# Routing by token lists, with row adds by DMA, in a Mamba and mixture-of-experts block

### What does this kernel compute?

```python
xn = _layernorm(x)                                    # x: (2, 2048, 256)
# Mamba branch: d_in 512, state 16 per channel
x_, res = split(xn @ W_in)
x_conv = silu(causal_conv_4_taps(x_) + conv_b)
delta, Bm, Cm = split(x_conv @ W_x, [64, 80])
delta = softplus(delta @ W_dt + b_dt)
state = exp(delta * A) * state + delta * Bm * x_conv  # along the tokens, for each channel and state
y = (state * Cm).sum(states) + x_conv * D
mamba = (y * silu(res)) @ W_out
# experts: 15 of width 256, the 3 best of each token, and a shared one of width 512
topk_w, topk_idx = top_k(softmax(xn @ gate_w.T), 3)
topk_w = topk_w / topk_w.sum()
h = xn @ fc1_w.T + fc1_b; xh, g = split(h)
yexp = (gelu(g) * xh * geglu_mult) @ fc2_w.T + fc2_b
ffn = sum over the 3 experts of topk_w * yexp  +  shared_expert(xn)
return x + mamba + ffn
```

### What does the change do?

The slots hold no rows any more. For every choice, an entry of two numbers (token number plus one, and weight) is scattered into a small table; the table is loaded once, turned by TensorE, and becomes lists of token numbers and weights. Each tile gathers its rows from the normalized rows in memory. An array of sums begins as a copy of the input; shared outputs, projected Mamba outputs and weighted expert rows are added to it by DMAs that add at their destination, each issued by GpSimd after it has waited for the one before. At the end the array is copied to the output. Two of the shared expert's chunks run ahead of the scan loop and six in its first steps. Pairs of expert tiles begin at unit 53 and then every 6.5 units, 62 tiles in all. The fc2 weights are scaled once, ahead of the loop. In two of eight units GpSimd adds the two products, and TensorE sums one operand in place of two. ScalarE loads a table set that holds both exp and log ahead of their use.

```diff
+    NTILE = (TOPK * T + E * (ST - 1)) // ST
+    NTILE += NTILE % 2
+    NPAIR = NTILE // 2
...
+    w2_dram = dram("expert_fc2_scaled", [E, P, NF * DM])
+    slot_table = dram("slot_table", [LH * P, 2])
+    acc = dram("sums", [T + NST * P, DM])
...
+        FIRST = 53
+        begun = {FIRST + 13 * k // 2: k for k in range(NPAIR)}
+        SHARED = range(2, NC)
+        PAIRED = (2, 5)
+
+        users = [["F0", "F3"], ["F1", "X0"], ["F2", "D0"], []]
...
+            for e in range(W2R):
+                load_fc2(e)
+            for c in range(NC):
+                store_rows(c)
+            for e in range(E):
+                sp.wait_ge(s_w2m, e + 1)
+                sp.dma_start(w2_dram[e], w2st[e % W2R][:, 0:NF * DM]).then_inc(s_w2s[e % W2R], 16)
+                if e + W2R < E:
+                    load_fc2(e + W2R)
+            for lo in range(0, T, T // 4):
+                sp.dma_start(acc[lo:lo + T // 4, :], xr_rows[lo:lo + T // 4, :]).then_inc(s_acc, 16)
+            sp.dma_start(acc[T:T + NST * P, :], xr_rows[0:NST * P, :]).then_inc(s_acc, 16)
...
+            for i in range(2):
+                sp.wait_ge(s_ya[i], added(NTILE - 2 + i))
+                sp.wait_ge(s_pa[i], NC * 16)
+            for lo in range(0, T, T // 8):
+                sp.dma_start(out_rows[lo:lo + T // 8, :], acc[lo:lo + T // 8, :]).then_inc(s_out, 16)
+            sp.wait_ge(s_out, 8 * 16)
...
+            def shared_in(kind, q, e, first):
+
+                if q >= 2:
+                    pe.wait_ge(s_xS, (q - 1) * 16)
+                for f in range(NF):
+                    name = f"{kind}{q}{e}{f}"
+                    opened(pe, name)
+                    for m in range(KM):
+                        mm = pe.matmul(bank(name)[:, :], w1[e][:, m, (first + f) * P:(first + f + 1) * P],
+                                       (xnT[q] if q < 2 else xnS)[:, m, :], start=(m == 0), stop=(m == KM - 1))
+                    mm.then_inc(fill(name), 1)
+
+            def shared_out(q):
+
+                for f in range(NF):
+                    emptied(pe, f"SE{q}1{f}")
+                for half in range(2):
+                    name = f"SO{q}{half}"
+                    opened(pe, name)
+                    for t in range(NST):
+                        tok = (half * NST + t) * P
+                        for e in range(2):
                             for f in range(NF):
+                                mm = pe.matmul(bank(name)[:, t * DM:(t + 1) * DM], act[e][:, f, tok:tok + P],
+                                               w2[e][:, f, :], start=(e == 0 and f == 0), stop=(e == 1 and f == NF - 1))
+                    mm.then_inc(fill(name), 1)
 
             def in_project(name, c, block):
...
             def sum_states(unit):
 
                 pe.wait_ge(s_hC, unit + 1)
-                for i in range(NS):
+                for i in range(1 if unit % NG in PAIRED else NS):
                     mm = pe.matmul(ya[:, :], ident[:, :], hC[unit % HCR][:, i, :], start=False,
                                    stop=False, skip_group_check=True)
                 mm.then_inc(s_ns, 1)
...
+            pe.wait_ge(s_wsm, 2)
+            for q in range(2):
+                for e in range(2):
+                    shared_in("SG", q, e, NF)
+                    shared_in("SE", q, e, 0)
+                if q == 0:
+                    rank()
+                shared_out(q)
...
+                    unit = s * NG + j
+                    if j == 0 and s + 1 in SHARED and s > 0:
+                        shared_in("SE", s + 1, 1, 0)
+                    k = begun.get(unit)
+                    if k is not None:
+                        turn_rows(2 * k)
...
+                    k = begun.get(unit - 3)
+                    if k is not None:
+                        expert_in(f"E{2 * k}", 2 * k, 0)
+                        expert_in(f"E{2 * k + 1}", 2 * k + 1, 0)
+                    k = begun.get(unit - 5)
+                    if k is not None:
+                        expert_out(2 * k)
+                        expert_out(2 * k + 1)
...
             def copy_out(t):
 
                 name = f"O{t}"
                 filled(sa, name)
                 if t >= 2:
-                    sa.wait_ge(s_mys[t % 2], (t // 2) * NST * 16)
-                sa.activation(ys[t % 2][:, :, :], bank(name)[:, :].rearrange("p (t d) -> p t d", d=DM), ACT.Copy)\
+                    sa.wait_ge(s_ya[t % 2], added(t - 2))
+                else:
+                    sa.wait_ge(s_ya[t % 2], NC * 16)
+                for r in range(NST):
+                    e = sa.activation(ys[t % 2][:, r, :], bank(name)[:, r * DM:(r + 1) * DM], ACT.Copy,
+                                      scale=share[:, t * NST + r:t * NST + r + 1])
+                e.then_inc(free(name), 1)
...
-            gp.wait_ge(s_zf, (NC + 1) * 16)
...
-                            gp.indirect_dma_start(x_slots[:, :],
-                                                  bass.IndirectOffsetOnAxis(ix[j][:, k * NT + t:k * NT + t + 1], 0),
-                                                  stage[j][:, t, :], None).then_inc(s_sc[j], 16)
...
+            def enter(i):
+
+                k, ct = divmod(i, NC * NT)
+                if ct == 0:
                     gp.wait_ge(s_slot, k + 1)
+                c, t = divmod(ct, NT)
+                col = c * TOPK * NT + k * NT + t
+                gp.indirect_dma_start(slot_table[:, :], bass.IndirectOffsetOnAxis(slot[:, col:col + 1], 0),
+                                      entry[:, col, :], None).then_inc(s_sc, 16)
+
+            def gather(t):
+
                 if t >= 2:
+                    emptied(gp, f"T{t - 2}")
                 for r in range(NST):
+                    col = t * NST + r
+                    gp.indirect_dma_start(xs[t % 2][:, r, :], None, xn_rows[:, :],
+                                          bass.IndirectOffsetOnAxis(gidx[:, col:col + 1], 0)).then_inc(s_mx[t % 2], 16)
+
+            before = [(s_acc, 5 * 16)]
+
+            def after_others(*done):
+
+                for signal, count in before:
+                    gp.wait_ge(signal, count)
+                before[:] = done
+
+            def add_shared(q):
+
+                for half in range(2):
+                    emptied(gp, f"SO{q}{half}")
+                after_others(*((s_ya[i], (q + 1) * 16) for i in range(2)))
+                for half in range(2):
+                    lo = q * TC + half * ST
+                    gp.dma_start(acc[lo:lo + ST, :].rearrange("(t p) d -> p t d", p=P), ys[half][:, :, :],
+                                 accum_op=ALU.add).then_inc(s_ya[half], 16)
+
+            def add_projected(c, half):
+
+                emptied(gp, f"P{2 * c + half}")
+                after_others((s_pa[half], (c + 1) * 16))
+                lo = c * TC + half * ST
+                gp.dma_start(acc[lo:lo + ST, :].rearrange("(t p) d -> p t d", p=P), pst[half][:, :, :],
+                             accum_op=ALU.add).then_inc(s_pa[half], 16)
+
+            def add_rows(t):
 
                 emptied(gp, f"O{t}")
+                after_others((s_ya[t % 2], added(t)))
                 for r in range(NST):
+                    col = t * NST + r
+                    gp.indirect_dma_start(acc[:, :], bass.IndirectOffsetOnAxis(sidx[:, col:col + 1], 0),
+                                          ys[t % 2][:, r, :], None, compute_op=ALU.add).then_inc(s_ya[t % 2], 16)
+
...
+            EARLY, PER = 12, 3
+            gp.wait_ge(s_zf, 16)
             exp_and_log(0)
+            for i in range(EARLY):
+                enter(i)
+            for q in range(2):
+                add_shared(q)
+            entered = EARLY
             for s in range(NSTEP):
...
+                    for i in range(entered, min(entered + PER, NSEL)):
+                        enter(i)
+                    entered = min(entered + PER, NSEL)
+                    k = begun.get(unit - 7)
+                    if k is not None:
+                        add_rows(2 * k)
+                    k = begun.get(unit - 8)
+                    if k is not None:
+                        add_rows(2 * k + 1)
+                    k = begun.get(unit + 4)
+                    if k is not None:
+                        if k == 0:
+                            gp.wait_ge(s_ix, 1)
+                            gp.wait_ge(s_xns, NC * 16)
+                            filled(gp, f"SE{NC - 1}10")
+                            filled(gp, f"SE{NC - 1}11")
+                        gather(2 * k)
+                    k = begun.get(unit + 3)
+                    if k is not None:
+                        gather(2 * k + 1)
+                    if j == 3:
+                        if s + 1 in SHARED and s > 0:
+                            add_shared(s + 1)
+                        if s + 1 < NSTEP:
+                            exp_and_log(s + 1)
+                    if j == 5 and d == 0 and c > 0:
+                        add_projected(c - 1, 0)
```

(190 more changed lines are left out.)

958 lines of the change are left out of this document (371 added, 587 removed).

### Where does the old version spend its time?

One profiled execution on the slowest core, in us unless ns is written; L12 is line 12 of the kernel. 1 busy time (PEld: TensorE's weight loads), 2 busy tenths in 40 slices (PEclk: granted clock), 3 DMA queues, 4 the chain that ended last, 5 costly groups with the idle time before them and its releaser, 6 DMA issues.

```text
span 1620.3 us, 17588 instructions
## 1 busy us (share of the span) xinstructions
PE 1332.3 (82%) x4292; PEld 768.0 (47%) x4292; DVE 1251.0 (77%) x1691; ACT 1042.8 (64%) x1746; POOL 909.5 (56%) x704
## 2 busy tenths in 40 slices
PE   2695995047989989998999899899989998999910
PEld 1353553014545645654565465556545654565510
DVE  6072221028999999999999999999999999999746
ACT  1210110038989798888778897988888798978400
POOL 0000576605667766666676667667667766777700
PEclk9797998567999999999999999999999999999965
DMA  9999655218658655865676586558657755775478
GB/s 320 278 165 191 200 165 172 88 38 295 201 188 304 225 170 191 305 218 180 240 264 197 190 295 214 181 188 306 226 180 260 256 188 179 287 228 206 143 246 285
DMA packets 151213, 350.45 MB, mean 216 GB/s; under 512 B 15232, under 2 KB 77584, under 8 KB 150992
## 3 DMA queue, kind: packets, MB, share of 16 engines
q1 hardware_dynamic: 108608, 281.91, 52.3%
q10 hardware_dynamic: 30608, 33.89, 9.3%
q0 software_dynamic: 11904, 33.62, 5.6%
HBM read 277.16 MB, written 63.82 MB: 210 GB/s over the span
## 4 chain that ended last, share of the span: by engine, by line
PE 30%; ACT 26%; issue 15%; another core or an unknown queue 10%; DVE 9%; POOL 5%; DMA 4%; DVEq 0%; SPq 0%; POOLq 0%; ACTq 0%
PE ya L665 10%; PE fh L711 7%; ACT scanbuf L916 6%; POOL slot_inputs L1075 4%; ACT L916 4%; DVE scanbuf L1330 4%; PE fh L689 4%; PE fh L639 2%; ACT L849 2%; DVE fh L1342 2%; PE fh L628 2%; PE fh L724 2%; DMA out<-xa 1%; ACT fh L839 1%
## 5 line engine op out<-in xcount | busy, mean ns | idle before, releaser
L1122 POOL TENSOR_TENSOR scanbuf<-scanbuf 128x1024 f32<-128x1024 f32 x256 | 603.4, 2360 | 308.4 <-DVE scanbuf L1330 181.3
L665 PE MATMUL ya<-scanbuf,ident 128*128 128x512 f32 x1024 | 476.3, 596 | 15.4 <-POOL scanbuf L1122 15.3
L1330 DVE TENSOR_TENSOR_SCAN scanbuf<-scanbuf,state,db 128x512 f32<-128x512 f32 x384 | 477.6, 1268 | 0.0
L916 ACT ACTIVATE scanbuf<-delta,am 128x512 f32<-128x512 f32 x512 | 340.7, 714 | 120.8 <-DVE scanbuf L1330 118.6
L1312 DVE TENSOR_TENSOR db<-du,bbuf 128x512 f32<-128x512 f32 x512 | 329.2, 684 | 2.2 <-DMA bbuf<-bc_rows 2.2
L665 PEld LDWEIGHTS ya<-scanbuf,ident 128*128 128x128 f32 x1024 | 190.0, 190 | 221.9 <-issue 189.3
L711 PE MATMUL fh<-xsT,wp 128*128 128x256 f32 x1024 | 239.2, 387 | 28.7 <-ACT xsT L934 15.2
L711 PEld LDWEIGHTS fh<-xsT,wp 128*128 128x128 f32 x1024 | 193.0, 192 | 99.1 <-issue 74.8
L628 PE MATMUL fh<-xnT,win 128*128 128x512 f32 x256 | 125.1, 614 | 65.0 <-DMA slot_inputs<-scanbuf,ix 63.7
L1342 DVE SCALAR_TENSOR_TENSOR fh<-xr,cw,fh 128x512 f32<-128x512 f32 x96 | 71.6, 746 | 105.2 <-ACT fh L839 104.9
L1330 DVE TENSOR_TENSOR_SCAN scanbuf<-scanbuf,db 128x512 f32<-128x512 f32 x128 | 151.4, 1207 | 0.0
(11 more groups left out here) (145 smaller groups left out, 1532.4 us busy)
## 6 DMA issues: line engine op xcount, KB each, us to landing
scanbuf<-bc_rows SPq DMA_DIRECT2D x256, 512.0 KB, 4.4
wp<-in_packs SPq DMA_DIRECT2D x64, 514.0 KB, 5.4
bbuf<-bc_rows SPq DMA_DIRECT2D x64, 512.0 KB, 7.8
xs<-slot_inputs SPq DMA_DIRECT2D x64, 257.0 KB, 4.6
wp<-in_packs SPq DMA_DIRECT2D x64, 257.0 KB, 4.3
scanbuf<-expert_outputs ACTq DMA_DIRECT2D x24, 512.0 KB, 6.6
slot_inputs<-zero ACTq DMA_DIRECT2D x1, 11565.0 KB, 88.3
xnT<-xn_transposed SPq DMA_DIRECT2D x16, 512.0 KB, 6.4
```

Source lines behind the costliest of these rows:

```text
L665: mm = pe.matmul(ya[:, :], ident[:, :], hC[unit % HCR][:, i, :], start=False, stop=False, skip_group_check=True)
L916: e = sa.activation(dA[unit % DAR][:, i, :], delta[s % 2][:, :], ACT.Exp, scale=am[:, at:at + 1])
L1122: gp.tensor_tensor(hC[unit % HCR], h[unit % HR], Cb[unit % CRING], ALU.mult).then_inc(s_hC, 1)
L1330: dv.tensor_tensor_scan(h[unit % HR][:, i, :], dA[unit % DAR][:, i, :], db[:, i * TC:(i + 1) * TC], initial, ALU.mult, ALU.add).then_inc(s ...
```

### How fast was the old version?

| what | value |
|---|---|
| median of 3 runs | 1617.15 us (1614.04 to 1624.31) |
| the profiled execution's own time | 1622.11 us |
| its span | 1620.3 us |
| busy: PE, DVE, ACT, POOL | 1332.3, 1251.0, 1042.8, 909.5 us |
| mean granted TensorE clock | 0.933 |
| DMA, mean over the span | 216 GB/s |

### What did the forecast say?

The loop was taken as bound by TensorE and VectorE together, with GpSimd the limit in the first 28 units. Front 160, loop 1263 and tail 45 us summed to 1468; predicted 1465 us, range 1410 to 1530 us.

### Did it help?

New time over old: 1.0085, so slower.

The changed kernel takes 1632.32 us (median of 7 runs, 1626.72 to 1633.86) against 1617.15 us: the ratio is 1.0085, with a 95% interval of 1.0059 to 1.0112. Slower by just under 1%, where 9% less was forecast.

The account below looks back on a forecast made before the run.

Parts of the forecast that it names:

- The front and the tail: Before the loop: 160 us to the first scan, 213 us saved; after it: some 80 us shrinks to about 45.
- The early steps: First six loop steps: table entries make GpSimd the limit at about 6.2 us a unit for 28 units; about 285 us.
- the pace of the other 208 units: Later 26 loop steps: denser tiles add 2.9 us of TensorE a step, less 1.9; 37.6 us each, 978 us.
- The way to the other side: Loop: adds waiting in GpSimd's queue could make 5.8 us a unit, 1690 us whole; within 1% 0.02, slower 0.03.
- Adding the two products on GpSimd: Scan loop: two sums dropped from TensorE, claimed to take 1.9 us a step off it.

### Why was the prediction wrong?

**The cause.** The changed kernel is slower because the scan loop is set by GpSimd's in-order queue. The queue makes the C product of every unit, and for each tile the change put two gathers by list and two adds by list, with waits for landed adds, into it, where two plain scatters of 1.0 us stood before. In the last 208 units, which hold the expert tiles, a unit took 5.47 us, against 4.5 us before and 4.7 us forecast. With the waits between adds gone, expert rows written rather than added, and the tiles' rows loaded from SyncE's queue, the kernel took 1504 us, 115 us less than the 1619 us worked out for the changed kernel on that chip, and 6.4% less than the kernel before (interval 6.0 to 6.8%). (It leaves out the adding of expert rows, the choice of rows and the sum of its arrays at the end; the tiles, their matmuls and their bytes stay.)

**The front and the tail were forecast well, in their parts too.** The zeroing of the slots and the wait for row scatters were to go, and they did: the first scan starts at 143.2 us in place of 372.8 (160 was forecast). 44 us follow the last scan (45 forecast, 90 before).

**The early steps were near.** The forecast let the table entries make GpSimd the limit at about 6.2 us a unit and set 285 us for the first 48 units. They took 305 us. The profile of the changed kernel between 200 and 300 us shows GpSimd solid:

```profile
L1077 POOL DMA_INDIRECT slot_table<-entry,slot x42 | 41.3, 984 | 10.8 <-issue 9.9 <-PE ya L587 0.9
L1170 POOL TENSOR_TENSOR scanbuf<-scanbuf 128x1024 f32<-128x1024 f32 x15 | 37.5, 2500 | 0.3
```

Each entry takes 0.98 us and 0.3 us more until the next, and the 15 products wait 0.3 us in all. The 28 units with entries took 183 us, 6.5 us each; with the two products no longer added on GpSimd they took 6.2 us each. The 20 units behind them took 122 us, 6.1 us each, where 285 - 28 x 6.2 us left them 5.6 us. In every run here they took 6.0 to 6.2 us, so nothing taken off GpSimd's queue sped them up, and what holds them stays open.

**The step that failed is the pace of the other 208 units.** It was taken from TensorE's work alone (4.7 us a unit, 978 us in all); measured were 1138 us, 5.47 us a unit. GpSimd's load had been summed for the early units and not for these. The sum that was left out, by the changed kernel's own timeline:

```profile
903.09 1.63 POOL L1121 DMA_INDIRECT sums<-ys,sidx  x1 [0.16 <-issue]
905.02 1.57 POOL L1121 DMA_INDIRECT sums<-ys,sidx  x1 [0.30 <-issue]
906.05 1.84 POOL L1068 TENSOR_TENSOR spe<-spe,spl 128x512 f32<-128x512 f32 x1
907.28 2.94 POOL L1170 TENSOR_TENSOR scanbuf<-scanbuf 128x1024 f32<-128x1024 f32 x1
912.69 1.58 POOL L1121 DMA_INDIRECT sums<-ys,sidx  x1 [2.47 <-DMA sums<-ys,sidx]
914.57 1.57 POOL L1121 DMA_INDIRECT sums<-ys,sidx  x1 [0.31 <-issue]
915.57 2.96 POOL L1170 TENSOR_TENSOR scanbuf<-scanbuf 128x1024 f32<-128x1024 f32 x1
918.70 1.01 POOL L1086 DMA_INDIRECT xsbuf<-xn_rows,gidx  x1 [0.17 <-DMA sums<-ys,sidx]
920.01 0.99 POOL L1086 DMA_INDIRECT xsbuf<-xn_rows,gidx  x1 [0.30 <-DVE scanbuf L1231]
```

An add takes about 1.89 us of the queue and a gather 1.3 us, with the gaps. A pair of tiles, in 6.5 units, is then 4 x 1.89 + 4 x 1.3 + 6.5 x 2.52 (product and gap) + 1.6 x 1.4 (adding two products) + about 1.6 for the softplus additions and the projected sums: 33 us, or 5.1 us a unit. That alone is 93% of the measured 5.47 us. The other 0.4 us is about what the waits come to: in 146 units from 600 us on GpSimd waited 30.9 us for landed adds ahead of the row adds (one of 2.47 us stands in the rows above), and 35 us ahead of the products for VectorE and TensorE.

**The way to the other side was named and underrated.** The prediction named this very mechanism, each add waiting in GpSimd's queue for the one before, with gathers and adds beside the products, at 5.8 us a unit throughout, and left 5 chances in 100 that the time would not fall by over 1%. It gave no sum for the 5.8 us, and the price that it named doesn't reach them: with gathers and adds at 1.0 us each and 0.3 us between, the sum above comes to 30.6 us a pair, 4.7 us a unit. That is level with the 4.7 us of TensorE, so the count would have shown a queue with nothing to spare, and not yet the loss. The adds' 1.59 us, which no row of the kernel before shows, bring it to 5.1 us, and the waits to 5.47 us. The 5.8 us were thus too high, and a chance of 5 in 100 too low for two limits this close.

**What each part costs.** Alone, each against 1619 us: no waits between adds 67 us less; plain writes for adds 60 us; rows loaded by SyncE 51 us; the two products no longer added on GpSimd 26 us, although TensorE then does more. The first three together give 115 us, less than their sum of 178, since other limits come next. The order of the expert stages is one: GeLU one unit sooner changed nothing in the full kernel (1617 us, ratio 1.0082 against 1.0085), and took 18 us more off with GpSimd relieved (1485 us). TensorE's own work, 91% busy with the three taken off, is likely another; that is argued. In the kernel of 1485 us, which leaves out the same things, the stages were 141.5, 303, 997 and 42 us, where 160, 285, 978 and 45 us were forecast: the other 208 units took 4.8 us each, near the 4.7 us of TensorE's work, and the early units cost as much too much as the front saved. So the pace forecast from TensorE's work was nearly right, and GpSimd's load was the term that was missing. Its ratio of 0.9251 would give 1496 us on the chip of the first result, 31 us above the forecast of 1465 us.

**Adding the two products on GpSimd was a loss.** It was forecast as 1.9 us a step off TensorE. TensorE had that to spare once GpSimd was the limit: without it the kernel took 1592 us.

**The order of the adds, and who issues.** The Trainium skill, "DMA: Bandwidth & Descriptors", Rules for kernel authors, says that nothing holds the bytes of an accumulating DMA between its read and its write, so that an earlier DMA's semaphore must be waited for. Every kernel here that adds keeps adds to the same rows in order, so no run here shows what is lost without it; the runs show that the place of the wait matters: with arrays of their own for even tiles, odd tiles and projected outputs, the order came from a wait that ScalarE had anyway, and 67 us went. The Trainium skill, "Perfetto Trace Analysis", DMA Optimizations, says that balancing DMAs across the engines that can issue them may help where generating their descriptors is the bottleneck. The run with the rows loaded from SyncE's queue agrees, with 51 us less, though it also loaded consecutive rows in place of a list. A gather by list can't simply follow: the page "DMA: Bandwidth & Descriptors" of the Trainium skill, Issuing engine by pattern, names GpSimd alone for indirect DMAs, and no run here tried another.

### What carries over to other kernels?

Before work moves into a loop, add up each engine's queue for one round, DMA issues and the gaps between them included, and compare the sums: here an engine at 68% became the limit when issues of 1.3 to 1.9 us, with their gaps, were put into its queue. Where two sums come out level, an unpriced operation decides. In an in-order queue that also computes, a wait for a landed DMA stops the computing: let the order come from a wait on another engine, or from separate buffers. A change that saves 276 us outside a loop of 256 rounds is lost to 1.1 us a round.

### What did the runs show of the hardware?

- A scatter by list that adds costs GpSimd 1.59 us to issue (128 rows of 1 KB), one that writes 0.995 us, a gather 0.994 us, and an entry of only 8 bytes a row 0.98 us: the bytes hardly count. About 0.3 us lie between two issues.
- The C product's mean rose from 2.36 us to 2.58 us, and the longer records are those of products behind an adding DMA. In the rows at 914.57 and 915.57 us the product's record takes 2.96 us and begins 0.57 us before the add's record ends, so 2.39 us are left from there. Behind a gather it takes 2.36 us:

```profile
888.82 1.00 POOL L1086 DMA_INDIRECT xsbuf<-xn_rows,gidx  x1 [0.30 <-issue]
889.84 2.36 POOL L1170 TENSOR_TENSOR scanbuf<-scanbuf 128x1024 f32<-128x1024 f32 x1
```

  So an add costs the queue its whole record of 1.59 us, and the longer record of the product behind it costs nothing more; with plain writes in place of the adds the product's mean was 2.42 us.
